# Expert owners as a column, ScalarE's activations ahead of its copies, and every even block's third first-layer weights copied by DMA

## The chip, the cores and the metric

The kernel runs on one core of a Trainium2 chip. The metric is device time in microseconds (us) of one execution; the number compared is the median of several runs. A trace of one execution, taken by the hardware profiler, shows every engine: TensorE (PE, and PEld for its weight loads), VectorE (DVE), ScalarE (ACT), GpSimd (POOL), and SyncE (SP), which mostly issues DMAs.

## What is computed

One transformer layer on x of 8 tiles of 128 tokens (1024 tokens, 512 features). The first part is a gated cross attention with 32 heads of 128. The second part, which the change touches, is a mixture of experts, all in float32:

```
scores = softmax(xt @ router_w + router_b) + router_bias       # 16 experts in 4 groups
keep the 2 best groups; of those the 2 best experts; gate = their scores
for each expert e:  h = silu(xt @ w1 + b1) * (xt @ w2 + b2)
                    y += gate[:, e] * (h @ w3 + b3)
z = silu(xt @ sw1 + sb1) * (xt @ sw2 + sb2) @ sw3 + sb3        # shared expert, every token
out = x + tanh(g_ffn) * (y + z)
```

## The kernel before

**Staging.** The weights of the attention are projected first (to 430 us), then the 32 heads run (to some 780 us), then come the router and the shared expert (to 848 us), the expert blocks (852 to 920 us), and the sum of the routed results with the last stores (to the end). Each engine has its own instruction stream, written in order by hand; engines wait for each other on counting semaphores.

**Expert blocks.** Every token goes to two experts, so there are 2048 token rows. They are sorted by expert into groups of 32 rows; a group belongs to one expert, its owner. Four groups (Q = 4) make a block of 128 rows, and there are NB = 20 blocks. The owners are known only at run time: VectorE computes them from the running counts, and each engine reads those it needs into registers (`value_load`). Before the change they are computed twice: as `group_owner`, one per partition, which GpSimd uses to gather the biases, and as `owner`, 80 numbers in a row of one partition, which the `value_load`s read (L2217 to L2220). The semaphore `owner_ready` counts 1 for the first and 2 for the second.

**One block.** Its rows are gathered by GpSimd's indirect DMA (`load_x`, L848, tile xb, eight ahead). TensorE turns them (`turn_x`, L1333), ScalarE takes them to xbT. `block_h` (L1351) multiplies by the first-layer weights [128 x 1024 float32 per expert, 512 KB] of the four owners, in four strips of 32 rows at once: the first strip reads the resident weights ew12_s at a register's address, the others read three copies w12_b. VectorE makes the copies of strips 1 and 2 (`copy_w12`, L2241), ScalarE that of strip 3 (`third_w12`, through the helper at L1416). VectorE adds the bias (`add_bias`, L2273), ScalarE applies SiLU (L1717), VectorE multiplies (`gate_b`, L2278). TensorE turns the result (`turn_h`, L1341), VectorE takes it (`take_hT`, L2256), and `block_y` (L1364) multiplies by the second weights, again with copies (`copy_w3`, L2246, and ScalarE's `third_w3`). ScalarE takes y, and GpSimd scatters it to HBM (`store_y`, L870).

**Order.** All engines walk over pairs of blocks, j and j + 1. TensorE: turn_x of j + 2 and j + 3, turn_h of j - 2 and j - 1, block_h of j and j + 1, block_y of j - 2 and j - 1. VectorE: copy_w3 and take_hT of j - 2 and j - 1, then for each of j, j + 1 `add_bias`, two owners of two blocks later (`owners_of`, L2251), `gate_b`; then copy_w12 of j + 2 and j + 3. ScalarE in the pair:

```
for b in (j, j + 1):
    if b < NB:
        act.wait_ge(hb_biased, b + 1)
        nc.scalar.activation(silu_b[b % 2][:], h_b[b % 2][:, 0:P], ACT.Silu).then_inc(silu_b_done, 1)
        if b + 2 < NB:
            thirds.append(third_owner(b + 2))
            third_w12(b + 2, thirds[b + 2])
```

and then y of j - 2 and j - 1, and third_w3 of j and j + 1. SyncE loads the spread biases of block b (`bias_b`, L727, four buffers) as soon as add_bias of block b - 4 is done.

**Before the loop.** VectorE's `add_shared` (L2224) adds the shared expert's output, tile by tile; TensorE's `shared_y` of tile t waits for add_shared of tile t - 4. In the projection stage, SyncE issues each load of w_raw (512 KB) right behind a 1 MB store of kq, on the same queue. TensorE's block_h(0) waits for xbT of blocks 0 and 1 being taken (they free the turn banks for blocks 2 and 3), for the copies, and for seven add_shared.

Of the kernel before, what the change touches and what calls it, by code (L numbers as in the profile page):

```python
# [23 lines left out]
F32 = mybir.dt.float32  # L24
# [7 lines left out]
P = 128  # L32
# [98 lines left out]


def third_w12_count(b):

    return b + 1 + max(0, b // 2 - 1) * 2


def third_w3_count(b):

    return b + 1 + min(NB, b // 2 * 2 + 4)  # L140

# [7 lines left out]
def build(nc, x, x_turned, ctxT, mask, gains, pbias, lnw, wa, wv, wo, sw12, sw3, ew12, eb12, ew3, rw, rb, b3, out):  # L149
    with ExitStack() as stack:  # L150
# [78 lines left out]
        spare = place("spare", [P, NS], F32)  # L229
        owner_f = place("owner_f", [1, Q * NB], F32)  # L230
        bias_rows_s = place("bias_rows_s", [Q * NB, 2 * P], F32)
        group_i, group_no = place("group_i", [P, 1], I32), place("group_no", [P, 1], F32)
        group_ended = place("group_ended", [P, E], F32)
        group_owner_f, group_owner = place("group_owner_f", [P, 1], F32), place("group_owner", [P, 1], I32)
        block_no = place("block_no", [1, Q * NB], F32)
        gate_f = place("gate_f", [P, TOP * B], F32)
# [159 lines left out]
        at_owner = cursor[0]  # L396
        block_no_i = small("block_no_i", [1, Q * NB], I32)

# [5 lines left out]
        gates_hi = place("gates_hi", [P, B, 1 + E], F32R, at_sums)  # L404
        ended = place("ended", [1, Q * NB, E], F32, at_rt)
        assert Q * NB <= 10 * B
        w12_size = C * 2 * P * 4
# [4 lines left out]
        assert at_rt + w12_size + BB * 2 * P * 4 <= at_sums  # L412
        owner = place("owner", [1, Q * NB], I32, at_owner)
        round_up_i = small("round_up_i", [1, YB], I32)
# [123 lines left out]
        def _(sp):  # L538
# [183 lines left out]
            sp.wait_ge(x_rows_in, 16 * (B + 1))  # L722
            sp.wait_ge(owner_ready, 2)
            for b in range(NB):
                if b >= BB:
                    sp.wait_ge(hb_biased, b - BB + 1)
                sp.dma_start(bias_b[b % BB][:], bias_rows[Q * b:Q * (b + 1)].unsqueeze(1).broadcast_to([Q, HB, 2 * P]))\  # L727
                  .then_inc(bias_in[b % BB], 16)

            sp.wait_ge(stores_known, 1)  # L730
# [17 lines left out]
        def _(pool):  # L748
# [80 lines left out]
            nc.gpsimd.iota(rank_i[:], pattern=[[0, B], [-1, E]], base=E, channel_multiplier=0).then_inc(rank_done, 1)  # L829
            nc.gpsimd.iota(block_no_i[:], pattern=[[1, Q * NB]], base=0, channel_multiplier=0).then_inc(rank_done, 1)  # L830

# [24 lines left out]
            for b in range(XB):  # L856
                if b == XB_FIRST:
                    pool.wait_ge(owner_ready, 1)
                    nc.gpsimd.indirect_dma_start(
                        out=bias_rows_s[:], out_offset=None, in_=eb12,  # L860
                        in_offset=bass.IndirectOffsetOnAxis(ap=group_owner[0:Q * NB, 0:1], axis=0),
                        bounds_check=E - 1, oob_is_err=False).then_inc(bias_gathered, 16)
                    pool.wait_ge(shared_psum, B)
                load_x(b)
# [20 lines left out]
        def _(pe):  # L885
# [457 lines left out]
            def owner_of(b):  # L1343
                return pe.value_load(owner[0:1, Q * b:Q * b + 1], min_val=0, max_val=E - 1)

# [21 lines left out]

            pe.wait_ge(owner_ready, 2)
            pe.wait_ge(ew12_in, 16 * 4)
# [4 lines left out]
            for j in range(0, NB + 2, 2):  # L1374
                if j < NB:
                    owners += [owner_of(j), owner_of(j + 1)]
                for b in (j + 2, j + 3):
                    if b < NB:
                        turn_x(b)
                for b in (j - 2, j - 1):  # L1380
                    if b >= 0:
                        turn_h(b)
                for b in (j, j + 1):
                    if b < NB:
                        pe.wait_ge(xbT_sbuf, b + 1)
                        pe.wait_ge(w_copied, b + 1)
                        pe.wait_ge(third_copied, third_w12_count(b))

                        if b >= 2:
                            pe.wait_ge(hb_biased, b - 1)  # L1390
                        else:
                            pe.wait_ge(shared_added, B - 1 + b)
                        block_h(b, owners[b])
                if j == 2:
                    pe.wait_ge(ew3_in, 16 * 4)
                if j == NB:

                    for _ in range(2):
                        nc.tensor.matmul(ps_turn[0][:, 0:P], ones[:], ones[:], start=True, stop=True)
                for b in (j - 2, j - 1):  # L1400
                    if b >= 0:
                        block_y(b, owners[b])
# [9 lines left out]
        def _(act):  # L1412
# [255 lines left out]
            def take_xbT(b):  # L1668
                k = b % 2
                act.wait_ge(xbT_psum, b + 1)  # L1670
                copy(xbT[b % 4][:], ps_turn[k][:]).then_inc(xbT_sbuf, 1)
# [22 lines left out]
            def third_owner(b):  # L1694
                return act.value_load(owner[0:1, Q * b + Q - 1:Q * b + Q], min_val=0, max_val=E - 1)

            take_xbT(0)
            act.wait_ge(owner_ready, 2)
            act.wait_ge(ew12_in, 16 * 4)
            thirds = [third_owner(0), third_owner(1)]  # L1700
            third_w12(0, thirds[0])
            take_xbT(1)
            act.wait_ge(shared_psum, B)
            third_w12(1, thirds[1])
            for j in range(0, NB + 2, 2):
                for b in (j + 2, j + 3):
                    if b < NB:
                        take_xbT(b)
                if j == 0:
                    for m, t in enumerate(SUMMED):  # L1710
                        for n in range(TOP):
                            at = (TOP - 1 - n) * B + t
                            nc.scalar.activation(gate_diag[:, m, n], ident[:], ACT.Copy, scale=gate_f[:, at:at + 1])
                for b in (j, j + 1):
                    if b < NB:
                        act.wait_ge(hb_biased, b + 1)
                        nc.scalar.activation(silu_b[b % 2][:], h_b[b % 2][:, 0:P], ACT.Silu).then_inc(silu_b_done, 1)  # L1717
                        if b + 2 < NB:
                            thirds.append(third_owner(b + 2))
                            third_w12(b + 2, thirds[b + 2])  # L1720
                if j == NB:
                    take_hT(NB - 2)
                    take_hT(NB - 1)
                for b in (j - 2, j - 1):
                    if b >= 0:
                        take_y(b)
                if j == 0:
                    act.wait_ge(ew3_in, 16 * 4)
                for b in (j, j + 1):
                    if b < NB:  # L1730
                        third_w3(b, thirds[b])

            for m, t in enumerate(SUMMED):
# [7 lines left out]
        def _(dve):  # L1741
# [374 lines left out]
            V.tensor_tensor(shifted[:], logits[:], along(r1[0][:], E), ALU.subtract).then_inc(router_in, 1)  # L2116
            dve.wait_ge(rank_done, 15)
            rank = rt[2]
            V.tensor_copy(block_no[:], block_no_i[:])
            V.tensor_copy(round_up[:], round_up_i[:])  # L2120
# [89 lines left out]
            for n in range(TOP):  # L2210
# [4 lines left out]
            chain(V.tensor_reduce(group_owner_f[:], group_ended[:], AX.X, ALU.add))  # L2215
            V.tensor_scalar(group_owner[:], group_owner_f[:], float(E - 1), None, ALU.min).then_inc(owner_ready, 1)
            chain(V.tensor_tensor(ended[:], block_no[:].unsqueeze(2).broadcast_to([1, Q * NB, E]),  # L2217
                                  end[0:1].unsqueeze(1).broadcast_to([1, Q * NB, E]), ALU.is_ge))
            chain(V.tensor_reduce(owner_f[:], ended[:], AX.X, ALU.add))
            V.tensor_scalar(owner[:], owner_f[:], float(E - 1), None, ALU.min).then_inc(owner_ready, 1)  # L2220

# [28 lines left out]
            def owners_of(b):  # L2250
                return [dve.value_load(owner[0:1, Q * b + q:Q * b + q + 1], min_val=0, max_val=E - 1) for q in (1, 2)]  # L2251

# [4 lines left out]

            dve.wait_ge(owner_ready, 2)
            dve.wait_ge(ew12_in, 16 * 4)
            dve.wait_ge(x_rows_in, 16 * B)  # L2260
            dve.wait_ge(xT_psum, 1 + B)
            owners = [owners_of(0)]
            copy_w12(0)
            for t in range(5, B):
                add_shared(t)
            owners += [owners_of(1)]
            copy_w12(1)

            def add_bias(b):
                k = b % 2  # L2270
                dve.wait_ge(bias_in[b % BB], 16 + 16 * (b // BB + 1))
                dve.wait_ge(hb_psum, b + 1)
                V.tensor_tensor(h_b[k][:], ps_attn[k][:, 0:2 * P], bias_b[b % BB][:], ALU.add).then_inc(hb_biased, 1)  # L2273
# [97 lines left out]
```

## Time and profile before

| what | value |
|---|---|
| median of 3 runs | 948.46 us (946.05 to 949.21) |
| profiled execution, its own time | 945.3 us |
| its span from first to last instruction | 943.4 us |
| mean granted TensorE clock | 0.996 |
| TensorE busy over the span | 915.6 us (97%) |
| VectorE, ScalarE, GpSimd busy | 681.9, 414.4, 267.1 us |

A row of the trace gives the start in us from the span's start, the duration, the engine, the line, the operation, what it writes and reads, and in brackets how long the engine sat idle before it and what ended that. A mark of "issue" means that nothing that the profile shows ended the wait.

### The profile page before, as it was taken

The numbers are of one execution on the slowest core, as the hardware profiler recorded it, in microseconds if no ns is written. First come the engines' busy times: TensorE is split into PE (matmuls) and PEld (weight loads), VectorE is DVE, ScalarE is ACT, GpSimd is POOL, SyncE is SP. The second block draws the span as 40 slices with busy tenths as digits, with TensorE's granted clock in tenths as the row PEclk, the third lists the DMA queues.
The fourth block names the chain that finished last, engine by engine and source line by source line (L and its number), as shares of the span: only waits on it lengthen the run. The fifth ranks groups of instructions, "written<-read, shape, count | busy, mean of one in ns | idle before, by whom it ended". The sixth has DMA issues, their size and how long they took to land.

```text
span 943.4 us, 14831 instructions
## 1 busy us (share of the span) xinstructions
PE 915.6 (97%) x5283; PEld 753.5 (80%) x5283; DVE 681.9 (72%) x1136; ACT 414.4 (44%) x1004; POOL 267.1 (28%) x245
## 2 busy tenths in 40 slices
PE   9999999999999999999999999999999999988984
PEld 7888888888888788888889889889899887764541
DVE  5977889666666854654758778787877878796874
ACT  6334454333332432312755464554645515327862
POOL 1353434433343044002212232322322103035631
PEclk9999999999999999999999999999999999999998
DMA  7667453545455645457847646465463409365537
GB/s 255 218 211 239 150 185 134 199 135 194 142 185 172 203 153 212 155 192 277 306 152 297 219 153 229 145 227 199 173 229 127 151 3 385 134 241 170 173 114 273
DMA packets 68887, 181.87 MB, mean 193 GB/s; under 512 B 7151, under 2 KB 14175, under 8 KB 67408
## 3 DMA queue, kind: packets, MB, share of 16 engines
q1 hardware_dynamic: 63776, 170.61, 52.0%
q0 software_dynamic: 3248, 9.52, 3.1%
q8 instruction: 43, 0.70, 0.3%
q10 hardware_dynamic: 1792, 0.80, 0.3%
q14 instruction: 28, 0.23, 0.1%
HBM read 122.10 MB, written 59.86 MB: 193 GB/s over the span
## 4 chain that ended last, share of the span: by engine, by line
PE 69%; DVE 8%; issue 2%; DMA 2%; ACT 1%; DVEq 1%; POOL 0%; ACTq 0%; SPq 0%; POOLq 0%
PE ps_job L890 7%; PE ps_job L892 7%; PE ps_job L891 7%; PE ps_attn L1106 6%; PE ps_score L1078 6%; PE ps_turn L1092 3%; PE ps_score L950 1%; DVE w_b L2241 1%; PE ps_score L952 1%; PE ps_attn L950 1%; PE ps_attn L952 1%; PE ps_score L951 1%; PE ps_attn L951 1%; PE ps_attn L1020 1%; PE ps_score L1020 1%
## 5 line engine op out<-in xcount | busy, mean ns | idle before, releaser
L815 POOL TENSOR_TENSOR score_bias<-mask_bias,pos_bias 128x1024 f32<-128x1024 f32 x32 | 77.8, 2430 | 291.4 <-DVE probs L1975 184.1
L1426 ACT ACTIVATE probs<-probs,neg_max 128x128 f32<-128x128 f32 x256 | 99.6, 393 | 95.7 <-DVE neg_max L1978 95.7
L776 POOL TENSOR_TENSOR w_sum<-w_raw 128x256 f32<-128x256 f32 x30 | 23.6, 788 | 175.3 <-PE ps_score L952 75.2
L1106 PE MATMUL ps_attn<-pT,v_s 128*128 128x128 f32 x512 | 62.7, 276 | 0.4 <-ACT pT L1416 0.3
L1078 PE MATMUL ps_score<-kq_s 128*128 128x128 f32 x512 | 62.4, 275 | 0.0
L1106 PEld LDWEIGHTS ps_attn<-pT,v_s 128*128 128x128 f32 x512 | 59.8, 192 | 1.0 <-ACT pT L1416 0.7
L1078 PEld LDWEIGHTS ps_score<-kq_s 128*128 128x128 f32 x512 | 59.8, 192 | 0.2
L2002 DVE TENSOR_TENSOR acc<-ps_job,acc 128x512 f32<-128x512 f32 x56 | 37.9, 686 | 29.6 <-PE ps_job L892 29.6
L1416 ACT ACTIVATE w_hi<-w_raw 128x768 fp32r<-128x768 f32 (+3 forms) x38 | 31.3, 823 | 61.3 <-PE ps_score L952 27.3
L1416 ACT ACTIVATE w_hi<-w_sum 128x1024 fp32r<-128x1024 f32 x30 | 31.8, 1061 | 56.4 <-POOL w_sum L781 56.4
L1975 DVE TENSOR_TENSOR probs<-ps_score,score_bias 128x512 f32<-128x512 f32 x64 | 43.7, 683 | 15.4 <-PE ps_score L1078 12.8
L1416 ACT ACTIVATE pT<-ps_turn 128x512 f32<-128x512 f32 x64 | 34.5, 592 | 45.5 <-PE ps_turn L1092 45.5
L890 PE MATMUL ps_job<-wo_hi,attn_even_lo 128*128 128x512 f32 x128 | 51.2, 400 | 0.0
L892 PE MATMUL ps_job<-wo_hi,attn_even_hi 128*128 128x512 f32 x128 | 50.0, 391 | 0.0
L891 PE MATMUL ps_job<-wo_lo,attn_even_hi 128*128 128x512 f32 x128 | 49.8, 389 | 0.0
L1426 ACT ACTIVATION_READ_ACCUMULATOR probs<-probs,neg_max 128x1 f32 x256 | 49.0, 191 | 0.0
L1804 DVE TENSOR_TENSOR w_lo<-w_raw,w_hi 128x768 fp32r<-128x768 f32 (+1 forms) x31 | 42.2, 1361 | 7.8 <-ACT w_hi L1416 7.6
L1989 DVE TENSOR_TENSOR probs<-probs,row_scale 128x512 f32<-128x512 f32 x64 | 44.3, 692 | 2.2
L1978 DVE TENSOR_REDUCE neg_max<-probs 128x4 f32<-128x512 f32 x64 | 43.9, 687 | 2.2
L1351 PE MATMUL ps_attn<-ew_s,xbT 128*32 x160 | 36.4, 380 | 5.0 <-issue 2.9
L1809 DVE TENSOR_TENSOR w_lo<-w_sum,w_hi 128x1024 fp32r<-128x1024 f32 x30 | 36.8, 1226 | 5.2 <-ACT w_hi L1416 2.0
L779 POOL TENSOR_TENSOR w_sum<-w_sum,w_raw 128x256 f32<-128x256 f32 x30 | 38.2, 1274 | 2.3
(489 smaller groups left out, 2647.6 us busy)
## 6 DMA issues: line engine op xcount, KB each, us to landing
kq<-st SPq DMA_DIRECT2D x32, 1024.0 KB, 4.9
kq_s<-kq SPq DMA_DIRECT2D x64, 512.0 KB, 4.5
v_s<-v_all SPq DMA_DIRECT2D x8, 2048.0 KB, 10.8
w_raw<-wa_dram SPq DMA_DIRECT2D x31, 512.0 KB, 5.7
v_all<-st SPq DMA_DIRECT2D x24, 512.0 KB, 3.7
wo_raw<-wo_dram SPq DMA_DIRECT2D x8, 1024.0 KB, 7.7
ew_s<-ew_dram SPq DMA_DIRECT2D x4, 2048.0 KB, 12.6
v_raw<-wv_dram SPq DMA_DIRECT2D x11, 512.0 KB, 6.6
```

Of the source, the lines that this page charges most:

```text
L815: nc.gpsimd.tensor_tensor(score_bias[:], mask_bias[:], pos_bias[:, i % 2].unsqueeze(1).broadcast_to([P, B, P]), ALU.add).then_inc(bias_rea ...
L890: nc.tensor.matmul(psum, l_lo, r_hi, start=(k == 0), stop=False)
L891: nc.tensor.matmul(psum, l_hi, r_lo, start=False, stop=False)
L892: last = nc.tensor.matmul(psum, l_hi, r_hi, start=False, stop=(closed and k == n - 1))
L1078: last = nc.tensor.matmul(ps_score[half][:, cols(b)], kq_s[:, i % 2, 1, tok], kq_s[:, i % 2, 0, tok], start=True, stop=True)
L1106: last = nc.tensor.matmul(ps_attn[half][:, cols(b)], v_s[g % 2][:, BH * half + b, cols(j)], pT[:, half, cols(b)], start=True, stop=True)
L1416: return nc.scalar.activation(dst, src, ACT.Copy)
L1426: last = nc.scalar.activation(probs[i % 2][:, half, b], probs[i % 2][:, half, b], ACT.Exp, bias=neg_max[:, i % 2, half, b:b + 1], accum_ou ...
L1804: V.tensor_tensor(w_lo[p][:, 0:n], w_raw[p][:, 0:n], w_hi[p][:, 0:n], ALU.subtract).then_inc(w_split, 1)
L1975: V.tensor_tensor(probs[i % 2][:, half], ps_score[half][:].rearrange("p (b k) -> p b k", b=BH), score_bias[:, BH * half:BH * (half + 1)], ...
L1978: V.tensor_reduce(neg_max[:, i % 2, half], probs[i % 2][:, half], AX.X, ALU.max, negate=True)\
L1989: V.tensor_tensor(probs[i % 2][:, half], probs[i % 2][:, half], row_scale[:, half].unsqueeze(2).broadcast_to([P, BH, P]), ALU.mult).then_i ...
```

## The change

The second computation of the owners is dropped; the one-per-partition column is now `owner`, and every `value_load` reads it there. GpSimd gathers the biases after two blocks' rows instead of after five. ScalarE runs both SiLUs of a pair back to back and only then copies the third first-layer weights, and only those of odd blocks (and of block 0); it reads owners at the end of a pair, four blocks ahead. For the even blocks from 2 on, SyncE issues a DMA of 512 KB from ew12_s to w12_b, within SBUF, once block_h of block b - 2 is done. The DMA counts on the same semaphore as the bias of that block. Before the loop, ScalarE copies block 0's third weights ahead of taking xbT(0), and VectorE reads the owners of blocks 0 and 1 at once and spreads the last three add_shared between and behind its first copies.

```
+def third_by_dma(b):
+    return b >= 2 and b % 2 == 0
+def block_in_count(b):
+    return 16 + sum(32 if third_by_dma(m) else 16 for m in range(b % BB, b + 1, BB))
...
 SyncE:
             for b in range(NB):
                 if b >= BB:
                     sp.wait_ge(hb_biased, b - BB + 1)
                 sp.dma_start(bias_b[b % BB][:], ...).then_inc(bias_in[b % BB], 16)
+                if third_by_dma(b):
+                    e = sp.value_load(owner[Q * b + Q - 1:Q * b + Q, 0:1], min_val=0, max_val=E - 1)
+                    sp.wait_ge(hb_psum, b - 1)
+                    sp.dma_start(w12_b[b % 2][2][:], ew12_s[:, e]).then_inc(bias_in[b % BB], 16)
 GpSimd:
-                if b == XB_FIRST:
+                if b == 2:
                     pool.wait_ge(owner_ready, 1)
                     nc.gpsimd.indirect_dma_start(out=bias_rows_s[:], ...)
+                if b == XB_FIRST:
                     pool.wait_ge(shared_psum, B)
 TensorE, ahead of block_h(b):
-                        pe.wait_ge(third_copied, third_w12_count(b))
+                        if third_by_dma(b):
+                            pe.wait_ge(bias_in[b % BB], block_in_count(b))
+                        else:
+                            pe.wait_ge(third_copied, third_w12_count(b))
 ScalarE:
-            take_xbT(0)
-            act.wait_ge(owner_ready, 2)
-            act.wait_ge(ew12_in, 16 * 4)
-            thirds = [third_owner(0), third_owner(1)]
-            third_w12(0, thirds[0])
+            act.wait_ge(owner_ready, 1)
+            act.wait_ge(ew12_in, 16 * 4)
+            thirds = [third_owner(b) for b in range(4)]
+            third_w12(0, thirds[0])
+            take_xbT(0)
             take_xbT(1)
...
                         nc.scalar.activation(silu_b[b % 2][:], ..., ACT.Silu).then_inc(silu_b_done, 1)
-                        if b + 2 < NB:
-                            thirds.append(third_owner(b + 2))
-                            third_w12(b + 2, thirds[b + 2])
+                if j + 3 < NB:
+                    third_w12(j + 3, thirds[j + 3])
...
+                for b in (j + 4, j + 5):
+                    if b < NB:
+                        thirds.append(third_owner(b))
 VectorE:
-            V.tensor_scalar(group_owner[:], group_owner_f[:], float(E - 1), None, ALU.min).then_inc(owner_ready, 1)
-            chain(V.tensor_tensor(ended[:], ...))
-            chain(V.tensor_reduce(owner_f[:], ended[:], AX.X, ALU.add))
-            V.tensor_scalar(owner[:], owner_f[:], float(E - 1), None, ALU.min).then_inc(owner_ready, 1)
+            V.tensor_scalar(owner[:], group_owner_f[:], float(E - 1), None, ALU.min).then_inc(owner_ready, 1)
...
-            owners = [owners_of(0)]
+            owners = [owners_of(0), owners_of(1)]
             copy_w12(0)
-            for t in range(5, B):
-                add_shared(t)
-            owners += [owners_of(1)]
+            add_shared(5)
             copy_w12(1)
+            add_shared(6)
+            add_shared(7)
```

## Rows read from the trace of the kernel before

**Rows 1.** The page: the span, and busy time of each engine

```profile
span 943.4 us, 14831 instructions
```

**Rows 2.** The chain that ended last: start us, us, what; one pair

```profile
886.58 1.28 DVE w_b L2241 x2
...
890.72 0.68 ACT w_b L1416
```

**Rows 3.** VectorE in order of time, the same pair

```profile
885.36 2.50 DVE L2241 COPY w_b<-ew_s 128x1024 f32 x4
...
890.43 0.29 DVE L2278 TENSOR_TENSOR h_gate_b<-silu_b,h_b 128x128 f32<-128x128 f32 x1 [0.38 <-ACT silu_b L1717]
890.66 0.42 DVE L2273 TENSOR_TENSOR h_b<-ps_attn,bias_b 128x256 f32<-128x256 f32 x1
892.01 0.29 DVE L2278 TENSOR_TENSOR h_gate_b<-silu_b,h_b 128x128 f32<-128x128 f32 x1 [0.92 <-ACT silu_b L1717]
892.22 2.50 DVE L2241 COPY w_b<-ew_s 128x1024 f32 x4
```

**Rows 4.** TensorE in order of time: block_h of 0, 2, 10 (first, last matmul), 18

```profile
852.33 0.40 PE L1351 MATMUL ps_attn<-ew_s,xbT 128*32 x1
...
859.12 0.40 PE L1351 MATMUL ps_attn<-ew_s,xbT 128*32 x1 [1.04 <-DVE w_b L2241]
...
886.87 0.40 PE L1351 MATMUL ps_attn<-ew_s,xbT 128*32 x1 [0.23 <-issue]
...
888.40 0.38 PE L1351 MATMUL ps_attn<-ew_s,xbT 128*32 x1
...
915.37 0.40 PE L1351 MATMUL ps_attn<-ew_s,xbT 128*32 x1 [1.03 <-DVE w_b L2241]
```

**Rows 5.** TensorE's waits from 859 to 918 us: total, times, longest

```profile
PE ps_attn L1351 <- issue: 2.9, 7, 0.8
PE ps_attn L1351 <- DVE w_b L2241: 2.1, 2, 1.0
```

**Rows 6.** Windows: length, busy of PE, PEld, DVE, ACT, POOL, clock, DMA share, GB/s

```profile
872.90:879.75 6.85, 6.59 (x91) 3.67 (x90) 5.56 (x16) 5.49 (x11) 4.75 (x4) 1.00 0.55 193
```

**Rows 7.** VectorE in order of time, ahead of the loop

```profile
837.40 1.47 DVE L2217 TENSOR_TENSOR ended<-block_no,scan 1x1280 f32<-1x1280 f32 x1
838.91 1.47 DVE L2219 TENSOR_REDUCE owner_f<-ended 1x80 f32<-1x1280 f32 x1
...
840.53 1.39 DVE L2224 SCALAR_TENSOR_TENSOR acc<-ps_job,gain,acc 128x512 f32<-128x512 f32 x2
...
845.11 1.29 DVE L2241 COPY w_b<-ew_s 128x1024 f32 x2 [0.76 <-issue]
```

**Rows 8.** TensorE in order of time, ahead of the loop

```profile
838.30 0.70 PE L1298 MATMUL ps_job<-b_s,gT 96*128 96x512 f32 x2 [0.34 <-ACT gT L1416]
...
841.41 0.47 PE L1292 MATMUL ps_job<-w_hi,hT_lo 128*128 128x512 f32 x1 [1.94 <-DVE acc L2224]
...
847.98 1.04 PE L1333 MATMUL ps_turn<-ident,xb 128*128 128x128 f32 x8
...
851.77 0.63 PE L1333 MATMUL ps_turn<-ident,xb 128*128 128x128 f32 x4 [1.78 <-ACT xbT L1416]
```

**Rows 9.** ScalarE in order of time, ahead of the loop

```profile
848.62 0.60 ACT L1416 ACTIVATE xbT<-ps_turn 128x512 f32<-128x512 f32 x1 [9.98 <-PE ps_turn L1333]
...
850.08 1.06 ACT L1416 ACTIVATE w_b<-ew_s 128x1024 f32 x1 [0.87 <-issue]
851.05 0.58 ACT L1416 ACTIVATE xbT<-ps_turn 128x512 f32<-128x512 f32 x1
```

**Rows 10.** 24 stores of 512 KB, SBUF to HBM (v_all, L578): issue to landing

```profile
DMA to landing us min/median/max: 2.8/3.7/10.7
```

**Rows 11.** 30 loads of 512 KB (w_raw, L558): issue to landing

```profile
DMA to landing us min/median/max: 5.6/5.7/8.6
```

**Rows 12.** The gathers of token rows (xb, L848): issue to landing

```profile
DMA to landing us min/median/max: 3.7/5.9/7.1
```

More of the change, by code:

```diff
@@ L130, in stores @@
     return 16 * ((s // 2 + 1) if s < KQ else KQ // 2 + 2 * ((s - KQ) // 2 + 1))
+def third_by_dma(b):
+    return b >= 2 and b % 2 == 0
+def block_in_count(b):
+    return 16 + sum(32 if third_by_dma(m) else 16 for m in range(b % BB, b + 1, BB))
 def third_w12_count(b):
-    return b + 1 + max(0, b // 2 - 1) * 2
+    return 2 if b == 1 else 1 if b == 0 else 2 + 3 * ((b - 3) // 2) + 1
 def third_w3_count(b):
-    return b + 1 + min(NB, b // 2 * 2 + 4)
+    return 2 + 3 * (b // 2) + (1 if b // 2 * 2 + 3 < NB else 0) + b % 2 + 1
 def need(eng, sem, count):
@@ L229, in build @@
         spare = place("spare", [P, NS], F32)
-        owner_f = place("owner_f", [1, Q * NB], F32)
         bias_rows_s = place("bias_rows_s", [Q * NB, 2 * P], F32)
@@ L233, in build @@
         group_ended = place("group_ended", [P, E], F32)
-        group_owner_f, group_owner = place("group_owner_f", [P, 1], F32), place("group_owner", [P, 1], I32)
-        block_no = place("block_no", [1, Q * NB], F32)
+        group_owner_f, owner = place("group_owner_f", [P, 1], F32), place("owner", [P, 1], I32)
         gate_f = place("gate_f", [P, TOP * B], F32)
@@ L396, in build @@
         at_owner = cursor[0]
-        block_no_i = small("block_no_i", [1, Q * NB], I32)
         row_no = place("row_no", [P, P], F32, at_row_no)
@@ L404, in build @@
         gates_hi = place("gates_hi", [P, B, 1 + E], F32R, at_sums)
-        ended = place("ended", [1, Q * NB, E], F32, at_rt)
-        assert Q * NB <= 10 * B
         w12_size = C * 2 * P * 4
@@ L412, in build @@
         assert at_rt + w12_size + BB * 2 * P * 4 <= at_sums
-        owner = place("owner", [1, Q * NB], I32, at_owner)
         round_up_i = small("round_up_i", [1, YB], I32)
@@ L722, in _ @@
             sp.wait_ge(x_rows_in, 16 * (B + 1))
-            sp.wait_ge(owner_ready, 2)
+            sp.wait_ge(owner_ready, 1)
             for b in range(NB):
@@ L829, in _ @@
             nc.gpsimd.iota(rank_i[:], pattern=[[0, B], [-1, E]], base=E, channel_multiplier=0).then_inc(rank_done, 1)
-            nc.gpsimd.iota(block_no_i[:], pattern=[[1, Q * NB]], base=0, channel_multiplier=0).then_inc(rank_done, 1)
             nc.gpsimd.memset(gates[:, :, 0:1], 1.0).then_inc(rank_done, 1)
@@ L860, in _ @@
                         out=bias_rows_s[:], out_offset=None, in_=eb12,
-                        in_offset=bass.IndirectOffsetOnAxis(ap=group_owner[0:Q * NB, 0:1], axis=0),
+                        in_offset=bass.IndirectOffsetOnAxis(ap=owner[0:Q * NB, 0:1], axis=0),
                         bounds_check=E - 1, oob_is_err=False).then_inc(bias_gathered, 16)
+                if b == XB_FIRST:
                     pool.wait_ge(shared_psum, B)
@@ L1343, in owner_of @@
             def owner_of(b):
-                return pe.value_load(owner[0:1, Q * b:Q * b + 1], min_val=0, max_val=E - 1)
+                return pe.value_load(owner[Q * b:Q * b + 1, 0:1], min_val=0, max_val=E - 1)
             def block_h(b, e):
@@ L1366, in block_y @@
                 last.then_inc(yb_psum, 1)
-            pe.wait_ge(owner_ready, 2)
+            pe.wait_ge(owner_ready, 1)
             pe.wait_ge(ew12_in, 16 * 4)
@@ L1694, in third_owner @@
             def third_owner(b):
-                return act.value_load(owner[0:1, Q * b + Q - 1:Q * b + Q], min_val=0, max_val=E - 1)
+                return act.value_load(owner[Q * b + Q - 1:Q * b + Q, 0:1], min_val=0, max_val=E - 1)
+            act.wait_ge(owner_ready, 1)
+            act.wait_ge(ew12_in, 16 * 4)
+            thirds = [third_owner(b) for b in range(4)]
+            third_w12(0, thirds[0])
             take_xbT(0)
-            act.wait_ge(owner_ready, 2)
-            act.wait_ge(ew12_in, 16 * 4)
-            thirds = [third_owner(0), third_owner(1)]
-            third_w12(0, thirds[0])
             take_xbT(1)
@@ L2116, in _ @@
             V.tensor_tensor(shifted[:], logits[:], along(r1[0][:], E), ALU.subtract).then_inc(router_in, 1)
-            dve.wait_ge(rank_done, 15)
+            dve.wait_ge(rank_done, 14)
             rank = rt[2]
-            V.tensor_copy(block_no[:], block_no_i[:])
             V.tensor_copy(round_up[:], round_up_i[:])
@@ L2215, in _ @@
             chain(V.tensor_reduce(group_owner_f[:], group_ended[:], AX.X, ALU.add))
-            V.tensor_scalar(group_owner[:], group_owner_f[:], float(E - 1), None, ALU.min).then_inc(owner_ready, 1)
-            chain(V.tensor_tensor(ended[:], block_no[:].unsqueeze(2).broadcast_to([1, Q * NB, E]),
-                                  end[0:1].unsqueeze(1).broadcast_to([1, Q * NB, E]), ALU.is_ge))
-            chain(V.tensor_reduce(owner_f[:], ended[:], AX.X, ALU.add))
-            V.tensor_scalar(owner[:], owner_f[:], float(E - 1), None, ALU.min).then_inc(owner_ready, 1)
+            V.tensor_scalar(owner[:], group_owner_f[:], float(E - 1), None, ALU.min).then_inc(owner_ready, 1)
             def add_shared(t):
@@ L2250, in owners_of @@
             def owners_of(b):
-                return [dve.value_load(owner[0:1, Q * b + q:Q * b + q + 1], min_val=0, max_val=E - 1) for q in (1, 2)]
+                return [dve.value_load(owner[Q * b + q:Q * b + q + 1, 0:1], min_val=0, max_val=E - 1) for q in (1, 2)]
             def take_hT(b):
@@ L2256, in take_hT @@
                 V.tensor_copy(hT_b[k][:], ps_score[k][:, 0:P]).then_inc(hbT_sbuf, 1)
-            dve.wait_ge(owner_ready, 2)
+            dve.wait_ge(owner_ready, 1)
             dve.wait_ge(ew12_in, 16 * 4)
@@ L2261, in _ @@
             dve.wait_ge(xT_psum, 1 + B)
-            owners = [owners_of(0)]
+            owners = [owners_of(0), owners_of(1)]
             copy_w12(0)
-            for t in range(5, B):
-                add_shared(t)
-            owners += [owners_of(1)]
+            add_shared(5)
             copy_w12(1)
+            add_shared(6)
+            add_shared(7)
             def add_bias(b):
                 k = b % 2
-                dve.wait_ge(bias_in[b % BB], 16 + 16 * (b // BB + 1))
+                dve.wait_ge(bias_in[b % BB], block_in_count(b))
                 dve.wait_ge(hb_psum, b + 1)
```

## The prediction, made before the changed kernel ran

> **What bounds the kernel now.** The profiled execution took 945.3 us, its span is 943.4 us [rows 1]; the 1.9 us around the span are not touched. The median of the runs shown is 948.46 us, 3.16 us above the profiled one, so the sum is made on 945.3 and 3.16 is added at the end. The change touches only the stretch from 837 to 920 us, so I read that alone: first the chain of work that ended last, to see who sets the pace; then VectorE and TensorE in order of time over one pair of blocks, to see what each waits for; then the waits, to add up what can be won; then the stretch ahead of the loop in the same way; last the transfers, for the price of the new DMA.
>
> In the loop the chain does not run through TensorE. It goes from VectorE's copies to its other work, to ScalarE's SiLU, then 0.68 us through a ScalarE copy of third weights [rows 2], to the second SiLU, and back to VectorE. VectorE in order of time says the same: it comes back to its copies after 6.86 us (885.36 to 892.22), and stands idle 0.38 us ahead of gate_b(j) and 0.92 us ahead of gate_b(j + 1), both until a SiLU ends [rows 3]. ScalarE has put the 512 KB copy for block j + 2 between the two SiLUs.
>
> TensorE follows. block_h(10) starts at 886.87, 0.26 us after the second of four copies that began at 885.36 and take 2.50 us together (885.36 + 1.25 = 886.61) [rows 3, 4]. In one pair it is busy 6.59 of 6.85 us [rows 6]. Its only idle time over nine pairs is ahead of block_h: 2.9 + 2.1 = 5.0 us [rows 5]. That is the most the loop can give back. The loop lasts 63.04 us from block_h(0) to block_h(18), 9 periods, of which the first is 6.79 [rows 4].
>
> Ahead of the loop VectorE spends 1.47 + 1.47 us on the second list of owners before add_shared(0) at 840.53, and TensorE idles 1.94 us for it [rows 7, 8]. Then turn_x(3) waits 1.78 us for xbT(1), which ScalarE takes only after the third copy for block 0 [rows 8, 9].
>
> **The change, part by part.**
>
> *Owners once.* add_shared(0) then waits for the shared expert's first tile alone. Two bias products take 0.70 us from 838.30, so the first ends near 838.75 and add_shared(0) starts near 838.85 instead of 840.53. TensorE's next shared_y comes 0.88 us behind that start, as before (841.41 - 840.53): 839.73, a gain of 1.68 us [rows 7, 8]. turn_x(0) moves from 847.98 to 846.30.
>
> *ScalarE's order at the start.* ScalarE is idle 9.98 us before xbT(0) [rows 9]; the four owner reads and block 0's copy (1.06 us) fit in there at no cost. Before, xbT(0) came 0.64 us behind turn_x(0): now 846.94. It takes about 0.6, xbT(1) follows to about 848.05, and turn_x(3) starts 0.14 us later, as it did (851.05 + 0.58 = 851.63 to 851.77): 848.2. block_h(0) came 0.56 us behind that start: 848.76 against 852.33 [rows 4, 8, 9]. Gain 3.57, both parts together.
>
> *VectorE's order at the start.* block_h(0) also needs copy_w12(0) and seven add_shared. Two owner reads cost 0.76 us, four at most 1.5 [rows 7]. Moved by 1.68, the fifth add_shared ends at 842.68; reads to 844.2, copy 1.29 to 845.5, an add, copy, add at 0.7, 1.3 and 0.7 to 848.2, plus 0.15 to TensorE: 848.35. That is before 848.76, so nothing is lost, with 0.4 us to spare. If ScalarE's gain were larger, this would be next.
>
> *The bias gather earlier.* It moves three row gathers ahead. The gather of block 2's rows goes from 840.05 to about 841.4; by its row it lands 3.7 to 7.1 us later, middle 5.9, that is at 845.1 to 848.5, and turn_x(2) wants it near 847.6 [rows 12]. I take nothing; at the far end it costs 0.9. The biases come 3 to 4 us earlier, and SyncE with them.
>
> *SiLUs first.* silu(j + 1) no longer stands behind a copy. h_b(j + 1) ends at 890.66 + 0.42 = 891.08; SiLU and handing over took 0.38 for block j [rows 3], so gate_b(j + 1) starts at 891.46 instead of 892.01: VectorE's round falls from 6.86 to 6.31. Its owner reads stand in the same place and were hidden by the same 0.38. TensorE needs 6.59 busy, so it becomes the bound. What gap stays ahead of block_h no row shows; the ends are 0 and the smallest seen, 0.23 [rows 4]. I take 0.11, nearer 0, because block_h follows the copies by a quarter of a microsecond, as it would if it waited for them: a period of 6.70. The first pair has no block_y, and TensorE is busy only 6.79 - 1.04 = 5.75 of it; there gate_b(1) gains about 0.5, so 6.3. Loop: 6.3 + 8 x 6.70 = 59.9 against 63.04, a gain of 3.14. With a gap of 0 it is 4.0, with 0.23 it is 2.2.
>
> *ScalarE's copies.* Nine copies of 1.06 us go. ScalarE is busy 5.49 of 6.85 us [rows 6] and was in the chain only by order, so their worth is in the line above. The copy for block j + 3 stands behind the SiLUs and has some 3 us until block_h(j + 3).
>
> *The DMA.* Nine transfers of 512 KB. It may start when block_h(j) is done and must land before block_h(j + 2). block_h(10) takes 1.91 us to its last matmul's end (886.87 to 888.40 + 0.38 = 888.78) [rows 4], so at a period of 6.70 it has 4.79 us, less two hops of 0.14 as from ScalarE to TensorE above: it is hidden if it lands within 4.5 us. No transfer within SBUF is in the trace. The nearest from SBUF is the 512 KB store to HBM: 2.8 us at the least, 3.7 in the middle, 10.7 at the worst, two issued together [rows 10]. The other end is the 512 KB load with a 1 MB store ahead of it in the same queue: 5.7 in the middle [rows 11]. In the loop the DMA engines are 55% busy at 193 GB/s [rows 6], so 0.87 MB of other traffic falls into 4.5 us, a little less than that 1 MB, and not all of it goes first. From 2.8 alone, 2.9 more for 1 MB ahead, and half to all of 0.87 MB: 4.1 to 5.3. I take 4.3, near the low end, because the biases keep SyncE's queue short. It is hidden by 0.2 us, and each 0.1 beyond 4.5 costs 0.9 us over nine blocks. bias_b(j + 3) stands behind the new wait on SyncE, but add_bias(j + 3) wants it a whole pair later.
>
> The Trainium skill (DMA: Bandwidth & Descriptors, "Anatomy of one DMA") splits a DMA into a fixed part of about 2.0 us and bytes over 436 GB/s, an estimate of 3.2 us for this one if nothing else moves; by it the sum stays as it is and the first rival below loses its chance. The least of rows 10 (2.8) agrees with it, the middle of rows 11 (5.7) does not, for that load has other bytes ahead; by that row the sum would be 952.5.
>
> *Sum:* 945.3 - 3.57 - 3.14 = 938.6; plus 3.16: **941.7 us**.
>
> **The rivals.**
>
> *The transfer comes late (decides from 4.5 us on).* TensorE waits ahead of each even block_h for DMA instead of VectorE. For: the DMA engines already work 55% of the time, and gathers and scatters are in flight in just these stretches. Against: rows 10, and the gathers run eight blocks ahead and so end before the loop does. At 4.75 us it costs 2.25 (944); at 5.25 all the gain (948.4); at 5.7, the middle of rows 11, 10.8 us: 952.5, slower than before. It ends slower by over 0.3% from about 5.6 us.
>
> The Trainium skill (same page, "Issuing engines are not separate DMA queues") says that DMAs from SyncE, ScalarE and GpSimd share the same 16 engines and interleave; by that rule this rival is the likelier.
>
> *The loop does not speed up.* The 0.23 us is TensorE's own time for its four waits, not VectorE's lateness ("issue" stands in the rows). Then the loop gains 2.2 at most, or only the irregular pairs: 942.6 to 943.5.
>
> *The start gains less.* A gather lands late, or owner reads across partitions cost more than 0.38 each; VectorE has 0.4 us to spare. Half of 3.57 lost: 943.5.
>
> **How the numbers follow.** Forecast as worked out (940.5 to 943.5): 0.52. The loop or the start gains less, or the transfer is late by up to 0.45 us (943.5 to 945.6): 0.22. Late by 0.45 to 1.1 (945.6 to 951.3): 0.16. Later still: 0.10. A measurement of this kernel tells 0.3% (2.85 us) from no change. So faster 0.74, same 0.16, slower 0.10. The range for 8 in 10: 939.5 (no gap in the loop and a run at the low side) to 948.5, which takes half of the third case. The likeliest case alone is 940.5 to 943.5.
>
> **What would show it.** Right: block_h(0) near 848.8; TensorE without the 1.94 and 1.78 us waits; VectorE's idle time ahead of the second gate_b down to 0.4; periods near 6.7, and VectorE, not TensorE, idling for block_h. Wrong: idle time of TensorE ahead of even block_h that ends with the DMA into w12_b, a landing over 4.5 us, or block_h(0) after 850.

## The result, and the profile after

The changed kernel is slower. Its median is 951.31 us (949.21 to 954.49, 16 runs), against 946.61 us (944.58 to 949.21, 16 runs) for the kernel before, run beside it. The ratio is 1.0049, 95% interval 1.0037 to 1.0061. Predicted were 941.7 us, and at most 948.5, from a median of 948.46 before: a ratio of 0.9929.

The profiled execution took 949.21 us. Its span is 4.0 us longer than before [rows 1]:

```profile
core 0: 947.4 us, clock 0.991
```

TensorE in order of time, the rows that answer to [rows 4] (block_h of 0, 2, 4, 6, 8, 10 and 18):

```profile
849.95 0.40 PE L1359 MATMUL ps_attn<-ew_s,xbT 128*32 x1
...
858.20 0.63 PE L1359 MATMUL ps_attn<-ew_s,xbT 128*32 x1 [1.37 <-ACT xbT L1427]
...
867.04 0.40 PE L1359 MATMUL ps_attn<-ew_s,xbT 128*32 x1 [0.67 <-issue]
...
874.61 0.40 PE L1359 MATMUL ps_attn<-ew_s,xbT 128*32 x1 [0.44 <-issue]
...
882.03 0.40 PE L1359 MATMUL ps_attn<-ew_s,xbT 128*32 x1 [0.79 <-DVE w_b L2249]
...
889.74 0.40 PE L1359 MATMUL ps_attn<-ew_s,xbT 128*32 x1 [0.86 <-DVE w_b L2249]
...
919.50 0.40 PE L1359 MATMUL ps_attn<-ew_s,xbT 128*32 x1 [1.03 <-DVE w_b L2249]
```

The start did gain: block_h(0) is at 849.95 instead of 852.33. The loop gave it back and more: from block_h(0) to block_h(18) it takes 69.55 us, 6.5 more than the 63.04 of before. The periods are 8.25 and 8.84 in the first two pairs, 7.42 from block 6 to block 8; before, the steady ones were about 6.85. A part of the second pair is TensorE's clock: the rows of block_h(2) last 0.63 us, and the granted clock is 0.50, the lower level of 1.2 GHz, from 858.00 to 861.39 (columns as in [rows 6]):

```profile
858.00:861.39 3.39, 3.19 (x32) 1.63 (x36) 2.90 (x8) 0.00 (x0) 1.05 (x1) 0.50 0.83 256
```

VectorE over one pair answers to [rows 3], and ScalarE in the same pair shows that its part of the change does what it should:

```profile
870.82 0.29 DVE L2286 TENSOR_TENSOR h_gate_b<-silu_b,h_b 128x128 f32<-128x128 f32 x1 [0.38 <-ACT silu_b L1728]
871.03 0.42 DVE L2281 TENSOR_TENSOR h_b<-ps_attn,bias_b 128x256 f32<-128x256 f32 x1
872.90 0.29 DVE L2286 TENSOR_TENSOR h_gate_b<-silu_b,h_b 128x128 f32<-128x128 f32 x1 [1.46 <-issue]
873.11 2.69 DVE L2249 COPY w_b<-ew_s 128x1024 f32 x4
```

```profile
871.48 0.31 ACT L1728 ACTIVATE silu_b<-h_b 128x128 f32<-128x128 f32 x1 [0.69 <-DVE h_b L2281]
871.70 1.04 ACT L1427 ACTIVATE w_b<-ew_s 128x1024 f32 x1
```

silu(j + 1) ends at 871.79, but gate_b(j + 1) starts 1.11 us later. "issue" says that no other engine held it. The instructions of `owners_of` say what did. The columns are the queue, the instruction, its count, the least, middle and longest duration in ns, and the first and last start; after, in this stretch, and before, in the pair of [rows 3]:

```profile
L2259 DVEq TENSOR_LOAD <-owner x2: 529/673/817, 870.9 to 872.1; - x2
```

```profile
L2251 DVEq TENSOR_LOAD <-owner x2: 302/302/302, 890.7 to 891.3; - x2
```

VectorE's sequencer has to read two owners into registers between add_bias(j + 1) and gate_b(j + 1). Before, the reads began at 890.7 and 891.3, and with 0.3 us each and two short register instructions they were just done when gate_b(j + 1) started at 892.01 [rows 3]: they were hidden by the very SiLU that the change makes early. Afterwards nothing hides them, and they last longer. The chain that ended last, for 868 to 890 us, names them first (DVEq is VectorE's sequencer; before, they had 8.3% there):

```profile
by line: DVEq L2259 28.9%; DVE w_b L2249 25.1%; issue 19.2%; DVE w_b L2254 14.2%; DVE h_b L2281 4.7%; ACT silu_b L1728 4.3%; DVEq L2254 2.3%; DVE h_gate_b L2286 1.7%; DVEq L2249 1.6%; DVE hT_b L2264 1.1%
```

TensorE's waits from 859 to 926 us answer to [rows 5], and the window of one pair to [rows 6]: TensorE waits for VectorE, no wait there ends with the DMA into w12_b, and the DMA engines' share has gone from 0.55 to 0.75. (The wait ahead of block_h(2), at 858.20, lies before this stretch. ScalarE's xbT ended it, at 857.87; the semaphore of the first transfer was complete at 857.86.)

```profile
PE ps_attn L1359 <- DVE w_b L2249: 4.6, 5, 1.0
PE ps_attn L1359 <- issue: 1.5, 3, 0.7
PE ps_turn L1341 <- issue: 0.8, 3, 0.5
```

```profile
874.61:882.03 7.42, 6.63 (x90) 3.66 (x91) 5.70 (x15) 4.44 (x10) 4.50 (x5) 1.00 0.75 250
```

### The profile page after: what moved, and what is told of

It reads as the page before. It is cut to its first block, busy times and chain, and to the rows that moved or that the text cites. A ratio compares the mean times of both kernels' runs of the same rounds, so it can differ in the third digit from the quotient of the medians.

```text
span 947.4 us, 14853 instructions
## 1 busy us (share of the span) xinstructions
PE 919.8 (97%) x5283; PEld 755.6 (80%) x5283; DVE 679.9 (72%) x1132; ACT 405.7 (43%) x995; POOL 266.5 (28%) x244
## 4 chain that ended last, share of the span: by engine, by line
PE 71%; DVE 5%; issue 2%; DVEq 2%; DMA 2%; ACT 1%; POOL 0%; ACTq 0%; SPq 0%; POOLq 0%
PE ps_job L898 7%; PE ps_job L900 7%; PE ps_job L899 7%; PE ps_attn L1114 6%; PE ps_score L1086 6%; PE ps_turn L1100 3%; DVEq L2259 2%; PE ps_score L958 1%; PE ps_score L960 1%; PE ps_attn L958 1%; PE ps_attn L960 1%; PE ps_score L959 1%; PE ps_attn L959 1%; DVE w_b L2249 1%; PE ps_attn L1359 1%
```

## The experiments

The theories at the outset. R: the reads of owners, slowed by the DMA in flight, set VectorE's pace. C: a column of owners is slow to read in itself. L, a rival of the prediction: the transfer lands late. Each ratio is against the kernel before on the same chip, one chip for each group of four kernels. The loop is that of the profiled execution, from block_h(0) to block_h(18).

| kernel | SiLUs first | VectorE's reads | owners | DMA for blocks | ratio, 95% interval | loop, us |
|---|---|---|---|---|---|---|
| before | no | old place | row | none | 1 | 63.04 |
| the change | yes | old place | column | 2 to 18 | 1.0049 (1.0037 to 1.0061) | 69.55 |
| e1_reads_moved | yes | moved | column | 2 to 18 | 1.0017 (1.0007 to 1.0027) | 69.19 |
| e2_no_dma | yes | old place | column | none | 0.9971 (0.9953 to 0.9988) | 64.73 |
| e3_row | yes | old place | row | 2 to 18 | 1.0064 (1.0048 to 1.0079) | 72.12 |
| e4_column_only | no | old place | column | none | 1.0011 (0.9998 to 1.0025) | 63.62 |
| e5_late_dma | yes | moved | column | 14 to 18 | 0.9921 (0.9902 to 0.9941) | 59.48 |
| e6_store_512 | yes | old place | column | stores to HBM | 1.0010 (0.9999 to 1.0022) | 69.55 |
| e7_reads_no_dma | yes | moved | column | none | 0.9937 (0.9918 to 0.9955) | 59.01 |
| e8_silus_only | yes | old place | row | none | 0.9970 (0.9958 to 0.9983) | 62.29 |
| e9_before_reads | no | moved | row | none | 0.9984 (0.9974 to 0.9994) | 62.85 |
| e10_early_dma | yes | moved | column | 2 to 12 | 1.0015 (0.9999 to 1.0031) | 68.43 |
| e11_row_reads | yes | moved | row | none | 0.9928 (0.9916 to 0.9941) | 58.71 |
| e12_first_two | yes | moved | column | 2 and 4 | 0.9963 (0.9948 to 0.9979) | 62.09 |

**The reads moved, with the DMA.**

```diff
 for j in range(0, NB + 2, 2):
+    if j + 3 < NB:
+        owners[j + 3] = owners_of(j + 3)
     if j >= 2:
...
-            if b + 2 < NB:
-                owners.append(owners_of(b + 2))
+            if b == j and b + 2 < NB:
+                owners[b + 2] = owners_of(b + 2)
             gate_b(b)
```

> The changed kernel with VectorE's owner reads of block j+3 moved to the start of the iteration, ahead of the third copy, so that none stands between add_bias(j+1) and gate_b(j+1); column and DMA stay. Theory R (the DMA within SBUF slows the owner reads, and VectorE's unhidden reads set the pace) and theory C (a column of owners is slow to read in itself) both expect VectorE's wait ahead of gate_b(j+1) to fall from about 1.5 us to about 0.4, the period of a pair from 7.4-7.7 to 6.7-6.9 us, and 0.995 to 0.999 of the time of the kernel before. Theory L (the DMA's transfer into the third copy lands late and sets the pace) expects no gain over the change: 1.004 to 1.006.

Better than the change, but still slower than before: all three theories missed. VectorE no longer sets the pace; TensorE's longest waits are now two for the transfer, 5.4 us together. TensorE in order of time (block_h(2) and block_h(10)), and SyncE's issue of the first of these two transfers:

```profile
858.14 0.63 PE L1359 MATMUL ps_attn<-ew_s,xbT 128*32 x1 [4.03 <-DMA w_b<-ew_s]
...
890.56 0.40 PE L1359 MATMUL ps_attn<-ew_s,xbT 128*32 x1 [1.37 <-DMA w_b<-ew_s]
```

```profile
850.63 0.58 SPq L736 DMA_DIRECT2D w_b<-ew_s  x1
```

From its issue to TensorE's first matmul it took 7.5 us; with the second, issued at 884.66, it took 5.9. Windows of this kernel (columns as in [rows 6]) show what it met:

```profile
850.00:854.00 4.00, 3.60 (x54) 2.13 (x42) 1.84 (x5) 2.25 (x7) 3.00 (x3) 1.00 0.78 227
854.00:858.00 4.00, 0.11 (x1) 0.00 (x0) 4.00 (x10) 2.22 (x5) 3.23 (x3) 0.77 1.00 342
858.00:862.00 4.00, 3.86 (x39) 1.86 (x43) 0.14 (x2) 0.00 (x0) 0.00 (x0) 0.50 0.53 183
```

From 854 to 858 the DMA engines are busy throughout (share 1.00) and TensorE does next to nothing, and then its granted clock is 0.50: a matmul of block_h(2) takes 0.63 instead of 0.40 us.

**No DMA; owners in a row with the DMA; the column alone.** The change, e2, e3 and, further down, e8 make a square of column and DMA with the SiLUs first. In e2 ScalarE copies both third weights of a pair behind the SiLUs; in e4 the kernel before gets the column and nothing else.

```diff
-                if third_by_dma(b):
-                    e = sp.value_load(...)
-                    sp.wait_ge(hb_psum, b - 1)
-                    sp.dma_start(w12_b[b % 2][2][:], ew12_s[:, e]).then_inc(bias_in[b % BB], 16)
...
-                if j + 3 < NB:
-                    third_w12(j + 3, thirds[j + 3])
+                for b in (j + 2, j + 3):
+                    if b < NB:
+                        third_w12(b, thirds[b])
```

> The changed kernel without the DMA: both third copies of a pair on ScalarE, behind the two SiLUs. Theory R: reads back to about 0.30 us each, period 6.65 to 6.8 us, 0.994 to 0.998 of the kernel before. Theory C: reads stay at 0.5 to 1.2 us, period about 7.4, 1.003 to 1.006. Theory L: reads as in the change but no late transfer, 0.994 to 1.000.

> The changed kernel with the owners in a row on one partition again, and the list computed twice as before; SiLUs first and the DMA stay. Theory R: reads still 0.6 to 1.2 us behind a DMA's issue, period 7.4 to 7.7, 1.005 to 1.009 (the change plus what is lost at the start). Theory C: reads 0.30 us, period about 6.8, 0.996 to 1.001. Theory L: 1.005 to 1.009 with reads at 0.30 us.

> The kernel before with the owners as a column, computed once; order of the activations and the copies as before, no DMA within SBUF. Theory R: reads about 0.30 us each, period 6.85 as before, the start 1.5 to 2.5 us earlier, 0.997 to 0.999. Theory C: reads 0.5 to 1.2 us, period above 7.2, 1.002 to 1.006. Theory L: as R, 0.997 to 0.999.

VectorE's owner reads between 846 and 926 us, for e4 (column, no DMA), e3 (row, DMA) and the changed kernel, columns as above:

```profile
L2239 DVEq TENSOR_LOAD <-owner x38: 303/312/747, 847.7 to 913.2; - x38
```

```profile
L2270 DVEq TENSOR_LOAD <-owner x36: 297/398/1029, 852.5 to 920.2; - x36
```

```profile
L2259 DVEq TENSOR_LOAD <-owner x36: 306/318/1445, 852.0 to 917.2; - x36
```

C is refuted: a column read takes 0.31 us without the DMA, and a row read is as slow as a column's with it (means 480 and 503 ns; 358 in e4, 343 before). e2 and e3 came out within R's ranges, but not as R had it in e2. Its loop is no faster than before, because the reads stand in the way even at 0.3 to 0.4 us; the chain, 868 to 890 us:

```profile
by line: DVEq L2256 24.1%; DVE w_b L2246 22.7%; issue 19.2%; DVE w_b L2251 15.2%; DVE h_b L2278 6.8%; DVE h_gate_b L2283 4.3%; DVE hT_b L2261 3.2%; DVEq L2251 2.3%; DVEq L2246 1.9%; ACT silu_b L1724 1.4%
```

e4 missed R's range: the column brought no time. In e3 TensorE waited 2.85 us for the first transfer ahead of block_h(2), though the reads stood in the old place.

**Late DMAs alone; the same bytes stored elsewhere.** After e1, theory T: traffic is the cost, where the transfers meet the gathers of rows. e5 is e1 with `third_by_dma` true for blocks 14, 16 and 18 only. e6 is e2 with a store that nobody waits for in the loop:

```diff
+                if b >= 2 and b % 2 == 0:
+                    e = sp.value_load(...)
+                    sp.wait_ge(hb_psum, b - 1)
+                    sp.dma_start(w_copy[b // 2], ew12_s[:, e]).then_inc(copies_out, 16)
```

> As e1, but the DMA within SBUF for blocks 14, 16 and 18 alone, behind the last gathers of rows; ScalarE copies for the even blocks before. Theory T (the 512 KB in flight hurt where they meet the gathers: TensorE waits for late rows or a late copy in the first pairs and owner reads grow): no wait on the DMA, pairs up to block 12 at 6.7 to 6.9 us, the last three at 6.35 to 6.65, and 0.994 to 0.996 of the kernel before. Rival V (a DMA within SBUF costs the same wherever it stands): 0.998 to 1.000.

> As e2 (no DMA into the third copy, ScalarE copies), plus a DMA that stores the same 512 KB from SBUF to HBM at the same place of SyncE's queue, which no engine waits for before the end. Theory T: traffic alone is the cost, so VectorE's owner reads rise from a mean of 0.37 us to 0.45-0.50, TensorE waits for gathers in the first pairs, and the time is 1.001 to 1.006 of the kernel before. Theory L (only the late landing in the third copy costs): as e2, 0.996 to 0.998.

e5 is better than T asked, and the profile names no wait for these transfers, though the pair from block 14 to block 16 takes 7.06 us instead of 6.55. e6 loses 0.39% against e2 (1.0010 against 0.9971, intervals apart) with a transfer whose landing holds nobody in the loop: traffic alone, here a store to HBM, costs. Its owner reads have a mean of 541 ns, those of e2 371:

```profile
L2264 DVEq TENSOR_LOAD <-owner x36: 305/542/1110, 850.2 to 915.1; - x36
```

**The reads moved without the DMA; the new order alone.** e8 keeps every reordering of the change, those of the start too, with the owners in a row and no DMA.

> As e2, with VectorE's owner reads of block j+3 at the start of the iteration. If the reads behind add_bias(j+1) hold VectorE's round even without the DMA, gate_b(j+1) starts about 0.5 us sooner, the period falls from a mean of 7.05 us to 6.65-6.8, and the time is 0.994 to 0.996 of the kernel before. If TensorE's own work is the bound, as e2: 0.997.

> The kernel before with the SiLUs (and the other activations) in the new order only: owners in a row computed twice, no DMA. If the column is worth what the prologue of the trace shows, 1.2 to 1.9 us: 0.998 to 1.000. If the column is worth nothing, as the comparison of the column alone says: 0.996 to 0.998 as e2.

Both are faster than before. In e7 the period is 6.55 us from block 4 to block 16, and TensorE is the bound, busy for the whole of it; one pair as a window:

```profile
874.62:881.17 6.55, 6.55 (x92) 3.57 (x91) 5.70 (x15) 5.45 (x11) 4.79 (x5) 1.00 0.61 191
```

e8 equals e2: a row costs no more than the column. In the steady pairs e8 gains nothing: from block 4 to block 12 its mean period is 6.86 us, as before. ScalarE's SiLU ends at 891.16, gate_b(j + 1) starts at 891.65, and between stand the two reads (VectorE, ScalarE, VectorE's sequencer):

```profile
890.39 0.42 DVE L2289 TENSOR_TENSOR h_b<-ps_attn,bias_b 128x256 f32<-128x256 f32 x1
891.65 0.29 DVE L2294 TENSOR_TENSOR h_gate_b<-silu_b,h_b 128x128 f32<-128x128 f32 x1 [0.83 <-ACT silu_b L1730]
```

```profile
890.85 0.31 ACT L1730 ACTIVATE silu_b<-h_b 128x128 f32<-128x128 f32 x1 [0.72 <-DVE h_b L2289]
```

```profile
L2267 DVEq TENSOR_LOAD <-owner x2: 302/302/302, 890.4 to 891.0; - x2
```

The mark in the second row names the SiLU, which had been done for 0.49 us.

**The last four.** e9 is the kernel before with only the reads moved, e11 is e8 with them moved, e10 and e12 are e1 with other sets of blocks in `third_by_dma`.

> The kernel before, with VectorE's owner reads of block j+3 at the start of the iteration and nothing else. Theory P (two things held gate_b(j+1), the late SiLU and the owner reads behind add_bias(j+1), and either alone is enough): VectorE still waits for the second SiLU, the period stays at 6.85 us, 0.999 to 1.001 of the kernel before. Rival: the reads alone held it, period below 6.7, 0.994 to 0.997.

> As e1, with the DMA within SBUF for blocks 2 to 12 alone; ScalarE copies for 14, 16 and 18. Theory T (the cost is where the DMA meets the gathers of rows): 1.000 to 1.004, all of e1's loss against e7, TensorE's waits for the DMA and for rows as in e1. Rival V (each DMA costs its share, a ninth of the 0.8% between e1 and e7): 0.998 to 0.9995.

> The kernel before with the activations first and VectorE's reads of block j+3 at the start of the iteration; owners in a row computed twice, no DMA. If the column is worth nothing, as e4 against before and e2 against e8 say: 0.992 to 0.995, as e7, with a period of 6.55 us. If the earlier start counts once TensorE is the bound: 0.996 to 0.998.

> As e1, with the DMA within SBUF for blocks 2 and 4 alone; ScalarE copies for all others. Theory T (the first two meet the four last gathers of the start, TensorE stands still for 3 to 4 us and then runs a block at 1.2 GHz): half or more of the loss of e1 against e7, 0.998 to 1.000, with the lost time ahead of block_h(2) and block_h(4). Rival V (equal shares): 0.995 to 0.996.

e9 gains 0.16%, a little beyond P's range, at an unchanged period of 6.84 to 6.88 in the middle of the loop (mean 6.86 from block 4 to block 12); its last three pairs are shorter by 0.2 to 0.35 us each. e8 (0.9970) and e9 (0.9984) multiply to 0.9954; e11, which has both edits, has 0.9928, and a mean period of 6.55 from block 4 to block 12. Either edit alone leaves the other's hold in place. VectorE of e11 over one pair, and the chain over the same stretch, in which nothing but TensorE is left:

```profile
880.22 0.29 DVE L2294 TENSOR_TENSOR h_gate_b<-silu_b,h_b 128x128 f32<-128x128 f32 x1 [0.38 <-ACT silu_b L1730]
880.43 0.42 DVE L2289 TENSOR_TENSOR h_b<-ps_attn,bias_b 128x256 f32<-128x256 f32 x1
881.22 0.29 DVE L2294 TENSOR_TENSOR h_gate_b<-silu_b,h_b 128x128 f32<-128x128 f32 x1 [0.38 <-ACT silu_b L1730]
```

```profile
876.63 3.59 PE ps_attn L1361 x64
880.22 1.72 PE ps_job L1374 x16
881.94 1.02 PE ps_turn L1343 x8
882.96 0.22 PE ps_score L1351 x2
```

e10 has all of e1's loss (1.0015), as T said. e12 missed T: two DMAs lose 0.26% against e7, a third of e1's 0.80% and not half, though TensorE does wait in the place T named. It lies just above V's range, while e10 refutes V:

```profile
859.01 0.63 PE L1368 MATMUL ps_attn<-ew_s,xbT 128*32 x1 [2.80 <-DMA w_b<-ew_s]
```

So the six early DMAs cost about 0.13% each (0.26 / 2, 0.78 / 6), 1.2 us, and the last three nothing that shows (e5 against e7). For two DMAs this is rough, as the intervals of e7 and e12 are some 0.15 to 0.2% to either side. A part of it is paid in clock: in the profiles of all six kernels with an early transfer or store, and in that of e2, block_h(2) runs in part at 0.63 us a matmul, in none of the others.

e5, e7 and e11 beat both kernels, at medians of 939.21, 940.21 and 939.25 us; their intervals overlap. e11 is the smallest edit of them.

## Why the prediction was wrong, point by point

**What bounds the kernel now** was read rightly in that it is VectorE's round, with ScalarE's copy between two SiLUs in the chain; that the owner reads filled the same gap was not seen. That 5.0 us was the most that the loop could give back holds too: e11 took 4.3 of it.

**SiLUs first** is the step that failed: "Its owner reads stand in the same place and were hidden by the same 0.38." For block j they were, as the sequencer reads while VectorE still works off its copies. For block j + 1 it is held until add_bias(j + 1) may go, so its reads start with h_b(j + 1) and need some 1.2 us. Of the 1.35 us from h_b(j + 1) to gate_b(j + 1) [rows 3] the early SiLU could thus save 0.1 to 0.2, not 0.55; in e8 the stretch is 1.26. Predicted was a period of 6.70; measured were 6.75 and 6.95 by turns in the middle of e8's loop, 6.86 on the mean, 6.55 once the reads were moved as well, with TensorE the bound as forecast, and 7.4 to 7.7 in the change. Moving the reads is worth 0.32% with the DMA (the change and e1) and 0.34% without it (e2 and e7).

**The DMA** is the second, and the larger. It was costed at nothing if it landed within 4.5 us, and at 4.3 us to land. The 4.3 was right in the middle: by the trace's updates of their semaphores, which the biases share, the nine transfers of the changed kernel had landed 3.4 to 5.8 us after their issue, 4.4 in the middle. But one value stood for all nine, and four of them came later than 4.5, as in e1 (3.0 to 7.2). Where TensorE waited for a transfer, it took 7.5 and 5.9 us up to the first matmul (e1), and 6.2 (e12: issued at 852.85). The Trainium skill (DMA: Bandwidth & Descriptors, "Anatomy of one DMA"), from which the prediction estimated 3.2 us, states its fit for DMAs that GpSimd issues, and this one is SyncE's; in these traces 3.2 is about the least, not the middle. Besides, a price was left out: the traffic lengthens other engines' register reads. In the change the reads come first, the round is so long (7.42) that the transfer mostly lands in it, and no wait names the DMA; with the reads out of the way (e1, e10, e12) the prediction's rival of a late transfer is what one sees. Either way the nine transfers cost 0.8% (1.0049 to 0.9971 for the change and e2, 1.0017 to 0.9937 for e1 and e7; with a row 0.94%, e3 and e8). With neither fault, e7 has 0.9937, near the 0.9929 that was forecast for the change. The Trainium skill (DMA: Bandwidth & Descriptors, "Issuing engines are not separate DMA queues") has all issued DMAs interleave on the same 16 engines; e1's window with a share of 1.00 and a late landing agrees.

**The start.** block_h(0) was predicted at 848.76. In the changed kernel's profile it is 1.2 us later, and there TensorE ran the shared expert's products ahead of it at the lower clock. The window from 834 to 836 us after, and the same before:

```profile
834.00:836.00 2.00, 2.00 (x6) 1.57 (x6) 1.90 (x8) 0.29 (x2) 0.06 (x1) 0.52 1.03 394
```

```profile
834.00:836.00 2.00, 1.98 (x9) 1.63 (x10) 1.89 (x8) 0.57 (x3) 0.00 (x0) 1.00 1.02 387
```

Seven of the 14 profiles have this dip, of row and column kernels alike, and no edit is common to these seven alone. Without the dip, the column kernels with SiLUs first (e1, e2, e6, e7, e10) start block_h(0) at 848.1 to 848.5: the step's size was right or small. In the medians the column's part is not seen: e4 and before, e2 and e8, e7 and e11 are equal within their intervals. With the dip the bias products come later, at 839.54 instead of 838.30, and add_shared(0) waits for them. It was forecast near 838.85; without the dip it starts at 838.63 and 838.21 (e1, e7), with it at 840.05 in the changed kernel and at 840.04 in e4, hardly ahead of the row's 840.53 [rows 7]:

```profile
840.05 1.41 DVE L2232 SCALAR_TENSOR_TENSOR acc<-ps_job,gain,acc 128x512 f32<-128x512 f32 x2 [2.86 <-PE ps_job L1306]
```

So with the dip and the new order, kernels with a row and with the column start block_h(0) at much the same time: at 850.36 and 850.37 (e11, e3), and at 849.95 to 850.76 (the change, e5, e12). Why the dip comes in some executions stays open. Part of e2's start goes into its second pair, 8.46 us long, in which TensorE is busy for 8.30 at a mean granted clock of 0.80; where the rest went is open:

```profile
855.19:863.65 8.46, 8.30 (x90) 4.39 (x91) 5.79 (x15) 4.43 (x9) 2.17 (x2) 0.80 0.57 184
```

**VectorE's order at the start**: four reads were put at 1.5 us at most; VectorE stood 2.0 us. **The bias gather earlier** was taken at nothing, and in e2 it cost next to nothing: add_bias(0) starts 2.07 us behind block_h(0) and add_bias(1) 3.87, before 2.07 and 3.80. In e10, where add_bias(1) waits 1.19 us for its biases, it starts 4.83 behind. **ScalarE's copies** showed no worth beyond their order: e5 and e7, with three DMAs and none, are equal within their intervals.

**The rivals.** The late transfer is treated above. That the 0.23 us ahead of block_h are TensorE's own is refuted: in e7 and e11 they vanish. That reads across partitions cost more is refuted by e4.

**Open.** e6 explains half of the change's loss against e2 by the medians (0.39 of 0.78%), though its profiled loop, 69.55 us, is as long as the change's. What share of the other half is late rows, what late landings, was not separated.

## What to carry to other kernels

Register reads are instructions of an engine's queue: ahead of an instruction that is to start sooner, list them with their durations, and see whether the wait that is removed is what hid them. Two blockers in one gap are worth little one by one (0.30% and 0.16%, and nothing in the steady pairs) and 0.72% together. A DMA that relieves an engine isn't free because nobody waits for it: look at the DMA share of the stretch, and put it where the gathers are done.

## What the runs showed of the hardware

A register read of SBUF lasts about 0.31 us while the DMA engines are less than 60% busy in its own window (253 of VectorE's reads between 846 and 926 us in the 14 profiles; 9 over 400 ns), and has a mean of 496 ns where the share is 0.8 or more (182 reads; 106 over 400 ns, the longest 1445). It does so in the kernel before too, with no transfer within SBUF (21 reads with a mean of 301 ns, 11 with 418). Windows of three reads of the changed kernel, of 312, 817 and 1445 ns:

```profile
862.50:862.81 0.31, 0.31 (x14) 0.13 (x5) 0.00 (x0) 0.10 (x1) 0.00 (x0) 1.00 0.30 116
870.93:871.75 0.82, 0.82 (x12) 0.27 (x8) 0.52 (x2) 0.27 (x2) 0.82 (x1) 1.00 1.02 415
853.83:855.28 1.45, 1.13 (x9) 0.66 (x7) 0.34 (x1) 1.08 (x2) 1.00 (x1) 1.00 0.85 308
```
